# A state-space scan whose channels are worked in pairs: wider VectorE and GpSimd instructions, two pairs of PSUM banks, five preparatory steps moved to GpSimd

## The chip, the cores and the metric

The kernel runs on one core of a Trainium2 chip. The metric is the device time of one execution in microseconds (us), from the start of the program to its end. Engines are named as the profile does: PE is TensorE (PEld its weight loads), DVE is VectorE, ACT is ScalarE, POOL is GpSimd, SP is SyncE.

## What is computed

The reference is a chain of four blocks over a tensor x of 8 x 512 x 128: an attention block, a causal attention with a mixture of experts, a state-space block, and the causal attention with experts again. The change touches the state-space block alone. Cut to what matters:

```python
xz, gate = split(z @ W_in.T); xz = silu(xz)             # 256 inner channels
delta, b, c = params(xz)                                # 16 groups of 16 channels, 16 states
delta = softplus(delta); A = -exp(A_log)
deltaA = clip(delta * A, -10, 10); expA = exp(deltaA)
frac = where(abs(deltaA) < 1e-4, delta, (expA - 1) / (A + 1e-12))
Bu = frac * (b * u)                                     # u is xz
h_t = expA_t * h_(t-1) + Bu_t                           # over 512 tokens
y_t = sum over states of h_t * c_t
out = x + (y * silu(gate)) @ W_out.T
```

## The kernel before, in words

`space_scan` works through 8 batches of 512 tokens. The 256 inner channels are split into two halves `f` of 128; a half is 8 groups of 16 channels. The 128 partitions hold 8 groups x 16 states, so that one tile of 128 x 512 holds one channel of each group, for all states and tokens, and a half takes 16 such tiles, the "channels" j = 0 to 15. In all there are 8 x 2 x 16 = 256 of them.

For each channel j, TensorE spreads the channel's input over the states (`spread_channel`, L2038, from `stack`, into a PSUM bank u). VectorE multiplies it in place with `fb` = frac * b (`inputs`, L2262), and scans it along the tokens with `decay` (`scan`, L2270) into a buffer `st`. GpSimd multiplies the state with c (L2333) into a buffer `hc`, and TensorE sums over the states, four channels at a time (`sum_states`, L2048, set q of a half, in `y_ps`).

Rings set what may run ahead. Three PSUM banks hold u: `spread_channel` of channel j+3 waits for scan j. Four `st` buffers, eight `hc` buffers. PSUM has eight banks; the other five are two for z and one each for d, m and y.

The order on each engine is written out by hand, and each engine takes its instructions in that order, waiting on semaphores. The name of a wait is the step that it waits for:

- VectorE: inputs 0; then for each j: inputs j+1, scan j, and behind some j another step. Behind j = 5 the gate of the half before (L2277), behind j = 12 in the first half the sum onto the residual, `add` (L2282), and behind j = 7 to 15 the preparation of the next half: lost, log, softplus (delta), delta_a, small, frac, copy_predicated (`whole_delta`) and fb.
- TensorE: spread j, and behind some j another product. Behind 0 and 2 the sums of sets 2 and 3 of the half before; behind 3 `delta_of` the next half (L2004), behind 5 `c_of`, behind 8 and 12 the sums of sets 0 and 1 of this half, behind 12 also `b_of` (it writes the bank of delta, and so waits for softplus), behind 9, 11, 13 and 15 `stack_set` (L2029). In the first half of a batch `out` of the batch before stands behind 8 (L2056; it needs both gated halves) and `turn` behind 10 (L2064). `project` of the next batch (L1990) and `gate` (L1999) are at the border between the halves.
- ScalarE: the Silu, Exp, Ln and copies of the preparation, and the copies into `stack`.
- GpSimd: the product with c for each j, and `rest_of` and `third`, two differences of the preparation.

Two lines say how the ring binds TensorE to the scan, and which input VectorE takes ahead:

```python
pe.wait_ge(DS.sem, DS.at(i if PRIOR[j] >= 0 else i - 1, f"st{PRIOR[j] % GS}"))   # spread_channel
inputs(b, f, j + 1); scan(b, f, j)                                               # VectorE, for each j
```

Of the kernel before, what the change touches and what calls it, by code (L numbers as in the profile page):

```python
# [1917 lines left out]
def space_scan(nc, h, zt, wt, scratch):  # L1918
# [11 lines left out]
    HC, RING, STATES = 8, 3, 4  # L1930

    BANK = [j % RING for j in range(GS - 1)] + [1]
    PRIOR = [max((n for n in range(j - GS, j) if BANK[n % GS] == BANK[j])) for j in range(GS)]
    with Scope(nc, "ss") as sc:
        act_in = [sc.sb(f"in{i}", [P, S]) for i in range(2 * HALF)]
        a_neg, a_inv = sc.sb("a_neg", [P, 1]), sc.sb("a_inv", [P, 1])
# [5 lines left out]
        decay, fb, c_sb = ([sc.sb(f"{n}{f}", [P, S]) for f in range(HALF)] for n in ("decay", "fb", "c_sb"))  # L1942
        stack = [[sc.sb(f"stack{f}{q}", [STACK, S], BF16) for q in range(SETS)] for f in range(HALF)]
        st = [sc.sb(f"st{i}", [P, S]) for i in range(STATES)]
        hc = [scratch[:, i * NT:(i + 1) * NT, :].rearrange("p t d -> p (t d)") for i in range(HC)]
        gated = [sc.sb(f"gated{i}", [P, S]) for i in range(HALF)]
        yt = sc.sb("yt", [P, S])
        z_ps = [sc.ps(f"z{i}", [P, S]) for i in range(2)]
        d_ps, m_ps, y_ps = (sc.ps(f"{n}_ps", [P, S]) for n in "dmy")
        u_ps = [sc.ps(f"u{i}", [P, S]) for i in range(RING)]  # L1950
# [28 lines left out]
        with nc.Block() as block:  # L1979

            @block.tensor
            def _(pe):
# [4 lines left out]
                def project(b):  # L1987
                    for c in range(HALF):
                        pe.wait_ge(AG.sem, AG.at(b - 1, f"in{c}"))
                        pe.matmul(z_ps[c][:, :], w_in[:, c * P:(c + 1) * P], zt[:, b, :], start=True, stop=True)\  # L1990
                          .then_inc(*PI(f"z{c}"))

                def gate(b, c):

                    if c == 0:
                        pe.wait_ge(AW.sem, AW.at(b - 1, "yt"))
                    else:
                        pe.wait_ge(DW.sem, DW.at(b - 1, "add"))
                    pe.matmul(z_ps[c][:, :], w_in[:, (HALF + c) * P:(HALF + c + 1) * P], zt[:, b, :],  # L1999
                              start=True, stop=True).then_inc(*PG(f"z{c}"))  # L2000
# [32 lines left out]
                def spread_channel(b, f, j):  # L2033
# [3 lines left out]
                    pe.wait_ge(DS.sem, DS.at(i if PRIOR[j] >= 0 else i - 1, f"st{PRIOR[j] % GS}"))  # L2037
                    pe.matmul(u_ps[BANK[j]][:, :], spread[0:STACK, j % 4, :], stack[f][q][:, :], start=True, stop=True)\  # L2038
                      .then_inc(*PU(f"u{j}"))

                def sum_states(b, f, q):
# [4 lines left out]
                    pe.wait_ge(OH.sem, OH.at(i, f"hc{4 * q + 3}"))  # L2046
                    for n in range(4):
                        mm = pe.matmul(y_ps[32 * n:32 * (n + 1), :], gather[:, q, :], hc[(4 * q + n) % HC],  # L2048
                                       start=(q == 0), stop=(q == SETS - 1), skip_group_check=True)
                    mm.then_inc(*PY(f"y{q}"))  # L2050

                def out(b):
                    pe.wait_ge(DG.sem, DG.at(2 * b + 1, "gated"))
                    pe.wait_ge(AI.sem, AI.at(b + 1, "in0"))
                    for f in range(HALF):
                        mm = pe.matmul(z_ps[0][:, :], PACK_S.of(wt, "w_out")[:, f * D:(f + 1) * D], gated[f][:, :],  # L2056
# [11 lines left out]
                def batch(b, first, last):  # L2068
                    for f in range(HALF):
                        nxt = after(b, f)  # L2070
                        prepare = not (last and f)
                        for j in range(GS):
# [6 lines left out]
                            if f and not last and j == 0:  # L2079
                                project(b + 1)  # L2080
# [492 lines left out]
```

## Time and profile before

| | us |
|---|---|
| median of 3 runs | 2910.28 |
| lowest and highest | 2906.55, 2910.72 |
| the profiled execution, its own time | 2913.81 |
| its span, first to last instruction | 2912.1 |

The profiled execution took 1.7 us more than its span and is 3.5 us above the median. The mean granted clock of TensorE was 0.808 of full speed over the span.

How to read the rows below: a line of a timeline is the start in us from the span's start, the duration in us, the engine, the line of the kernel, the operation, out<-in and the count of instructions that were merged in it; in brackets stands the idle time of the engine before it and who ended it. A group of the view by line has busy us and mean ns of one instruction, then the idle time before them. Durations overlap a little at their ends where instructions of one engine follow each other without a gap, so the step from start to start is what counts.

### The profile page before, as it was taken

The page shows a single profiled execution, that of the slowest core. Times are in us where ns is not written, and L with a number is a line of the kernel's source. Part 1 is how long each engine was busy: PE and PEld are TensorE (multiplying, and loading weights), DVE is VectorE, ACT ScalarE, POOL GpSimd, SP SyncE. Part 2 cuts the span into 40 slices and gives each one's busy share as a digit, 9 for nine tenths or more (in the row PEclk, how much of TensorE's full clock was granted, in tenths as well). Part 3 has the DMA queues.
Part 4 walks back from the last instruction along what each step waited for, and adds up shares of the span by engine and source line. Part 5 has one row for each costly group of instructions (what it writes and reads, how often), then busy time and mean ns, then how long its engine had stood idle before and what let it go on. Part 6 is the DMA issues. An engine that isn't in the chain of part 4 may idle for free. (4 is left out here: it accounts for less than half of the span.)

```text
span 2912.1 us, 44043 instructions
## 1 busy us (share of the span) xinstructions
PE 2005.7 (69%) x10732; PEld 680.4 (23%) x10732; DVE 2075.6 (71%) x4301; ACT 1270.2 (44%) x1555; POOL 802.6 (28%) x992
## 2 busy tenths in 40 slices
PE   4479999998657888762226767676676578887622
PEld 2211222211222222242111111111123222222421
DVE  6647777788577878667258889898945777876671
ACT  5778999985432545400023333333223334554000
POOL 2200000000131323210225666666611313333102
PEclk8799999999777999855657677777688779998555
DMA  4332111210141111120300000000001411110203
GB/s 150 92 91 59 55 56 56 59 38 27 54 118 49 46 46 42 34 87 0 106 0 0 1 0 0 0 0 0 0 1 41 127 44 46 46 46 30 87 0 105
DMA packets 131987, 133.56 MB, mean 46 GB/s; under 512 B 18240, under 2 KB 120768, under 8 KB 131648
## 3 DMA queue, kind: packets, MB, share of 16 engines
q1 hardware_dynamic: 130624, 129.95, 15.4%
q0 software_dynamic: 1280, 2.62, 0.3%
q8 instruction: 38, 0.62, 0.1%
q14 instruction: 45, 0.37, 0.0%
HBM read 68.80 MB, written 57.02 MB: 43 GB/s over the span
## 5 line engine op out<-in xcount | busy, mean ns | idle before, releaser
L606 ACT ACTIVATE h_pr<-h_s 128x1024 f32<-128x1024 f32 x512 | 498.0, 1022 | 97.5 <-PE h_s L645 86.1
L945 ACT ACTIVATE layer_attn_pr<-layer_attn_s 128x1024 f32<-128x1024 f32 (+2 forms) x384 | 327.6, 881 | 341.3 <-PE layer_attn_s L995 340.9
L699 DVE TENSOR_REDUCE h_top<-h_m 128x1 f32<-128x512 f32 x512 | 333.3, 680 | 105.0 <-PE h_m L622 104.1
L2333 POOL TENSOR_TENSOR all_v<-ss_st,ss_c_sb 128x512 f32<-128x512 f32 x256 | 345.2, 1351 | 213.9 <-DVE ss_st L2270 212.5
L930 POOL TENSOR_SCALAR_AFFINE_SELECT layer_attn_pr<-layer_attn_pr 128x256 f32<-128x256 f32 (+1 forms) x384 | 185.5, 483 | 502.6 <-ACT layer_attn_pr L945 502.4
L1075 DVE CUSTOM_DVE_ANT_0 layer_attn_masked_m<-layer_attn_m,layer_attn_ramp 128x384 bf16<-128x384 f32 (+1 forms) x512 | 303.4, 614 | 20.1 <-PE layer_attn_m L967 13.0
L967 PE MATMUL layer_attn_m<-layer_attn_ks,layer_attn_qs 64*128 64x128 bf16 (+3 forms) x1024 | 283.2, 321 | 49.3 <-DVE layer_attn_top L1075 37.0
L2270 DVE TENSOR_TENSOR_SCAN ss_st<-ss_decay,ss_u 128x512 f32<-128x512 f32 x256 | 309.5, 1209 | 0.0
L658 PE MATMUL h_o<-h_pr,h_vq 128*32 128x512 f32 x2048 | 274.5, 608 | 0.5 <-ACT h_pr L606 0.5
L2038 PE MATMUL ss_u<-ss_stack,ss_spread 96*128 96x512 bf16 x256 | 117.4, 471 | 177.9 <-DVE ss_st L2270 177.8
L645 PE MATMUL h_s<-h_qs,h_ks 64*128 64x512 bf16 x1024 | 223.1, 386 | 6.9 <-ACT h_pr L606 5.6
L1071 DVE TENSOR_REDUCE layer_attn_top<-layer_attn_m 128x2 f32<-128x256 f32 (+1 forms) x256 | 142.9, 559 | 103.5 <-PE layer_attn_m L971 98.2
L2262 DVE TENSOR_TENSOR ss_u<-ss_fb,ss_u 128x512 f32<-128x512 f32 x256 | 174.0, 683 | 58.4 <-PE ss_u L2038 57.0
L1009 PE MATMUL layer_attn_o<-layer_attn_pr,layer_attn_vq 128*32 128x512 f32 (+3 forms) x2048 | 202.7, 469 | 4.3 <-POOL layer_attn_pr L930 4.0
L622 PE MATMUL h_m<-h_ks,h_qs 64*128 64x512 bf16 x512 | 190.9, 383 | 18.0 <-DVE h_top L699 17.5
L995 PE MATMUL layer_attn_s<-layer_attn_qs,layer_attn_ks 64*128 64x512 bf16 (+3 forms) x1024 | 178.9, 315 | 10.6 <-ACT layer_attn_pr L945 10.4
L587 POOL COPY h_vq<-all_v 128x128 f32<-128x128 f32 (+1 forms) x64 | 18.6, 293 | 526.4 <-PE h_o L658 526.4
L967 PEld LDWEIGHTS layer_attn_m<-layer_attn_ks,layer_attn_qs 64*128 64x128 bf16 x1024 | 85.9, 95 | 300.9 <-DVE layer_attn_top L1075 167.4
L645 PEld LDWEIGHTS h_s<-h_qs,h_ks 64*128 64x128 bf16 x1024 | 52.9, 93 | 257.9 <-ACT h_pr L606 224.2
L2048 PE MATMUL ss_y_ps<-all_v,space_wt_s 128*32 128x512 f32 x512 | 103.5, 894 | 5.7 <-POOL all_v L2333 4.7
L2169 ACT ACTIVATE ss_stack<-ss_m_ps 96x512 bf16<-96x512 f32 x64 | 37.8, 590 | 142.5 <-PE ss_m_ps L2029 142.5
L2038 PEld LDWEIGHTS ss_u<-ss_stack,ss_spread 96*128 96x128 bf16 x256 | 25.7, 102 | 312.7 <-DVE ss_st L2270 261.8
(347 smaller groups left out, 3061.5 us busy)
## 6 DMA issues: line engine op xcount, KB each, us to landing
layer_attn_qs<-stack_q SPq DMA_DIRECT2D x128, 98.0 KB
h_ks<-stack_k SPq DMA_DIRECT2D x128, 96.0 KB
stack_q<-heads_layer_q_part SPq DMA_DIRECT2D x96, 128.0 KB, 2.3
stack_k<-heads_layer_k_part SPq DMA_DIRECT2D x96, 128.0 KB, 2.3
layer_attn_ks<-stack_k SPq DMA_DIRECT2D x128, 96.0 KB
expert_planes<-layer_experts_in_zeros SPq DMA_DIRECT2D x16, 512.0 KB, 2.9
h_qs<-stack_q SPq DMA_DIRECT2D x64, 98.0 KB
stack_q<-heads_h_q_part SPq DMA_DIRECT2D x48, 128.0 KB, 2.3
```

The source lines that it names most:

```text
L606: act.activation(pr[2 * (p % 2) + p2][:, :, :], s_ps[p2][:, :, :], ACT.Exp, scale=1.0)\
L622: pe.matmul(m_ps[(g + n) % 2][:, :], qs[SECOND][q[1]][at, j // 2, qt * P:(qt + 1) * P], ks[SECOND][q[1]][at, j // 2, :], start=True, stop= ...
L645: mm = pe.matmul(s_ps[p2][:, par, :], ks[k][g][at, p2, kb * P:(kb + 1) * P], qs[k][g][at, p2, :], start=True, stop=True)
L658: mm = pe.matmul(o_of(g, c, k)[32 * j:32 * j + ONES, :], vq[parity(g, c, k)][:, kb, j, :], pr[2 * (p % 2) + j // 2][:, j % 2, :], start=(k ...
L699: dve.tensor_reduce(top[g % 2][:, j % 2, j // 2, qt:qt + 1], m_ps[(g + n) % 2][:, :], AX.X, ALU.max, negate=True).then_inc(m_read, 1)
L930: pool.affine_select(out=diag, in_=diag, compare_op=ALU.is_ge, fill=0.0, base=0, pattern=pattern, channel_multiplier=-1).then_inc(masked, 1)
L945: act.activation(pr_of(g, u)[:, :, 0:w], s_ps[u % 2][:, :, 0:w], ACT.Exp, scale=SCALE)\
L967: mm = pe.matmul(m[:, to:to + keys], qs[r][at, j // 2, qt * P:(qt + 1) * P], ks[r][at, j // 2, 0:keys], start=(k == 0), stop=not pair, ski ...
L1009: mm = pe.matmul(o_ps[g % 2][32 * j:32 * j + ONES, lo:S], vq[g % 2][:, kb, j, :], p, start=(kb == 0), stop=(kb == NT - 1), skip_group_chec ...
L1075: dve.tensor_tensor_reduce(out=masked_m[n % 2][:, 0:keys], in0=m[:, 0:keys], in1=ramp[:, S - keys:S], scale=-1.0, scalar=3e38, op0=ALU.add ...
L2270: dve.tensor_tensor_scan(out=st[j % STATES][:, :], data0=decay[f][:, :], data1=u_ps[BANK[j]][:, :], initial=0.0, op0=ALU.mult, op1=ALU.add ...
L2333: pool.tensor_tensor(hc[j % HC], st[j % STATES][:, :], c_sb[f][:, :], ALU.mult)\
```

## The change

Channels go in pairs n = 0 to 7. A pair's input takes two PSUM banks, and there are two such pairs (`RING` = 2) where there were three single banks; the z products share one bank. VectorE multiplies 128 x 1024 with `fb` repeated, and scans 1024 columns at once: `decay` has a second copy behind the first whose first column is zero, so that the second channel starts from nothing. GpSimd multiplies 128 x 1024 with c repeated. `st` has three pair buffers, `hc` four. Lost, log, delta_a, small and frac go from VectorE to GpSimd, behind the products of n = 2 to 6, and ScalarE takes over the subtraction of one in lost; on VectorE softplus stands behind n = 4, copy_predicated behind n = 6 and fb behind n = 7. On TensorE the gate products move behind j = 1 and 3 of the second half, and the first project product of the next batch behind j = 14 of the first half, the second to that half's end. The diff, cut to its core:

```diff
-    HC, RING, STATES = 8, 3, 4
-    BANK = [j % RING for j in range(GS - 1)] + [1]
+    HC, RING, STATES = 4, 2, 3
+    PAIRS = GS // 2
...
+        decay = [sc.sb(f"decay{f}", [P, 2, S]) for f in range(HALF)]
+        st = [sc.sb(f"st{i}", [P, 2, S]) for i in range(STATES)]
+        z_ps = sc.ps("z_ps", [P, S])
+        u_ps = [sc.ps(f"u{i}", [P, 2, S]) for i in range(RING)]
...
                 def project(b, c):
                     if c == 0:
+                        pe.wait_ge(DW.sem, DW.at(b - 2, "add"))
                     else:
+                        pe.wait_ge(AI.sem, AI.at(b, "in0"))
...
+                    n = j // 2
+                    if j % 2 == 0:
+                        pe.wait_ge(DS.sem, DS.at(i, f"st{n - RING}") if n >= RING else DS.at(i - 1, f"st{PAIRS - RING + n}"))
+                    pe.matmul(u_ps[n % RING][:, j % 2, :], spread[0:STACK, j % 4, :], stack[f][q][:, :], start=True, stop=True)\
...
-                    pe.wait_ge(OH.sem, OH.at(i, f"hc{4 * q + 3}"))
+                    pe.wait_ge(OH.sem, OH.at(i, f"hc{2 * q + 1}"))
...
                 def out(b):
                     pe.wait_ge(DG.sem, DG.at(2 * b + 1, "gated"))
-                    pe.wait_ge(AI.sem, AI.at(b + 1, "in0"))
+                    pe.wait_ge(AG.sem, AG.at(b, "in1"))
...
+                            if f and j in (1, 3):
+                                gate(b, j // 2, last)
+                            if not f and not last and j == 14:
+                                project(b + 1, 0)
...
+                        if not f and not last:
+                            project(b + 1, 1)
...
+                    act.activation(one[:, :], one[:, :], ACT.Identity, bias=minus[:, :]).then_inc(*AP("less"))
...
+                            act.activation(decay[f][:, 0, :], da[:, :], ACT.Exp)
+                            act.activation(decay[f][:, 1, 1:S], da[:, 1:S], ACT.Exp).then_inc(*AP("decay"))
...
+                for f in range(HALF):
+                    dve.memset(decay[f][:, 1, 0:1], 0.0)
+                dve.memset(minus[:, :], -1.0).then_inc(set_up, 1)
...
                 def softplus(b, f):
-                    dve.wait_ge(DP.sem, DP.at(2 * b + f, "log"))
+                    dve.wait_ge(OP.sem, OP.at(2 * b + f, "log"))
+                    dve.wait_ge(OP.sem, OP.at(2 * b + f - 1, "da"))
...
                 def whole_delta(b, f):
-                    dve.wait_ge(DP.sem, DP.at(2 * b + f, "frac"))
+                    dve.wait_ge(OP.sem, OP.at(2 * b + f, "frac"))
...
-                prepare = {7: (lost_part,), 8: (log,), 9: (softplus,), 11: (delta_a,), 12: (where_small,), 13: (fraction,), 14: (whole_delta,), 15: (fraction_b,)}
+                prepare = {4: (softplus,), 6: (whole_delta,), 7: (fraction_b,)}
...
+                    dve.wait_ge(PU.sem, PU.at(i, f"u{2 * n + 1}"))
+                    u = u_ps[n % RING][:, :, :]
+                    dve.tensor_tensor(u, fb[f][:, :].unsqueeze(1).to_broadcast([P, 2, S]), u, ALU.mult).then_inc(*DS(f"bu{n}"))
...
+                    dve.wait_ge(DS.sem, DS.at(i, f"bu{n}"))
+                    dve.wait_ge(OH.sem, OH.at(i, f"hc{n - STATES}") if n >= STATES else OH.at(i - 1, f"hc{PAIRS - STATES + n}"))
+                    dve.tensor_tensor_scan(out=flat(st[n % STATES]), data0=flat(decay[f]), data1=flat(u_ps[n % RING]),
+                                           initial=0.0, op0=ALU.mult, op1=ALU.add).then_inc(*DS(f"st{n}"))
...
+                        for n in range(PAIRS):
+                            if n + 1 < PAIRS:
+                                inputs(b, f, n + 1)
+                            scan(b, f, n)
+                            if n == 2 and f:
                                 gate(b, 0)
+                            elif n == 2 and not first:
                                 gate(b - 1, 1)
+                            if n == 5 and not f and not first:
                                 add(b - 1)
...
+                            pool.tensor_tensor(hc[n % HC], st[n % STATES][:, :, :],
+                                               c_sb[f][:, :].unsqueeze(1).to_broadcast([P, 2, S]), ALU.mult)\
+                                .then_inc(*OH(f"hc{n}"))
...
+                    pool.tensor_tensor(lost[:, :], one[:, :], soft[:, :], ALU.subtract).then_inc(*OP("lost"))
...
+                    pool.tensor_scalar(frac[:, :], decay[f][:, 0, :], 1.0, a_inv[:, :], ALU.subtract, ALU.mult)\
+                        .then_inc(*OP("frac"))
...
+                more = {1: (rest_of,), 2: (third, lost_part), 3: (log,), 4: (delta_a,), 5: (where_small,), 6: (fraction,)}
```

## Rows read from the trace of the kernel before

**Rows 1.** The page: busy time of each engine, share of the span, instructions.
```profile
PE 2005.7 (69%) x10732; PEld 680.4 (23%) x10732; DVE 2075.6 (71%) x4301; ACT 1270.2 (44%) x1555; POOL 802.6 (28%) x992
```

**Rows 2.** The scan's line: count, min/median/max ns, first and last start.
```profile
L2270 DVE TENSOR_TENSOR_SCAN ss_st<-ss_decay,ss_u x256: 1195/1209/1215, 1537.7 to 2116.3; 128x512 f32<-128x512 f32 x128
```

**Rows 3.** Windows, one batch: us, busy of PE, PEld, DVE, ACT, POOL, clock, DMA.
```profile
1683.00:1756.00 73.00, 50.89 (x156) 14.02 (x160) 64.52 (x82) 24.70 (x35) 46.31 (x36) 0.76 0.00 0
```

**Rows 4.** Timeline of VectorE: start us, us, engine, line, operation.
```profile
1686.36 0.67 DVE L2262 TENSOR_TENSOR ss_u<-ss_fb,ss_u 128x512 f32<-128x512 f32 x1
1686.94 1.21 DVE L2270 TENSOR_TENSOR_SCAN ss_st<-ss_decay,ss_u 128x512 f32<-128x512 f32 x1
1688.06 0.67 DVE L2262 TENSOR_TENSOR ss_u<-ss_fb,ss_u 128x512 f32<-128x512 f32 x1
```

**Rows 5.** Waits in the stage: us in total, times, longest us.
```profile
PEld ss_u L2038 <- DVE ss_st L2270: 261.8, 155, 5.4
DVE ss_u L2262 <- PE ss_u L2038: 56.4, 47, 3.1
```

**Rows 6.** Groups by line of VectorE: busy us, mean ns, idle before.
```profile
L1663 DVE TENSOR_TENSOR layer_route_low_hot<-layer_route_tie,all_wt 128x1024 f32<-128x1024 f32 x8 | 9.8, 1226 | 0.3
L1218 DVE TENSOR_TENSOR layer_prep_q_stay<-layer_prep_q_stay,layer_prep_q_swap 128x512 f32<-128x512 f32 x16 | 11.1, 692 | 0.5
```

**Rows 7.** Timeline of all engines: sum_states, a spread, VectorE's product behind it.
```profile
1699.39 1.94 PE L2048 MATMUL ss_y_ps<-all_v,space_wt_s 128*32 128x512 f32 x8
1701.26 0.45 PE L2038 MATMUL ss_u<-ss_stack,ss_spread 96*128 96x512 bf16 x1
1701.75 0.69 DVE L2262 TENSOR_TENSOR ss_u<-ss_fb,ss_u 128x512 f32<-128x512 f32 x1 [2.17 <-PE ss_u L2038]
```

**Rows 8.** Windows of 2 us: the granted clock is the number after POOL.
```profile
1696.00:1698.00 2.00, 2.00 (x3) 0.85 (x3) 2.00 (x4) 0.00 (x0) 1.74 (x2) 0.50 0.00 0
1702.00:1704.00 2.00, 1.17 (x12) 0.64 (x9) 2.00 (x3) 0.59 (x1) 0.36 (x1) 1.00 0.00 0
```

**Rows 9.** Timelines of TensorE: two spread products in a row.
```profile
1683.37 1.04 PE L2038 MATMUL ss_u<-ss_stack,ss_spread 96*128 96x512 bf16 x2 [0.68 <-DVE ss_st L2270]
...
1797.06 0.60 PE L2038 MATMUL ss_u<-ss_stack,ss_spread 96*128 96x512 bf16 x2
```

**Rows 10.** Timeline of GpSimd: two products with c in a row.
```profile
1692.27 2.49 POOL L2333 TENSOR_TENSOR all_v<-ss_st,ss_c_sb 128x512 f32<-128x512 f32 x2
```

**Rows 11.** Timelines of TensorE: out, sum_states and the spread behind them.
```profile
1695.69 3.77 PE L2056 MATMUL ss_z<-ss_gated,space_wt_s 128*128 128x512 f32 x4
...
1770.28 3.36 PE L2056 MATMUL ss_z<-ss_gated,space_wt_s 128*128 128x512 f32 x4
1773.57 1.06 PE L2048 MATMUL ss_y_ps<-all_v,space_wt_s 128*32 128x512 f32 x8
1774.57 0.39 PE L2038 MATMUL ss_u<-ss_stack,ss_spread 96*128 96x512 bf16 x1
```

**Rows 12.** Timeline of TensorE: turn, and project.
```profile
1775.44 0.60 PE L2064 MATMUL ss_z<-space_wt_s,ss_yt 128*128 128x128 f32 x4
...
1795.24 1.98 PE L1990 MATMUL ss_z<-all_zt,space_wt_s 128*128 x4
```

**Rows 13.** Timeline of TensorE: spread 12, (sum_states 1), b_of, spread 13.
```profile
1779.18 0.39 PE L2038 MATMUL ss_u<-ss_stack,ss_spread 96*128 96x512 bf16 x1 [1.60 <-DVE ss_st L2270]
...
1781.01 3.12 PE L2004 MATMUL ss_d_ps<-ss_in,space_wt_s 128*128 128x512 f32 x4
1783.97 0.38 PE L2038 MATMUL ss_u<-ss_stack,ss_spread 96*128 96x512 bf16 x1
```

**Rows 14.** Groups by line and form of GpSimd: busy us, mean ns, idle before.
```profile
L2333 POOL TENSOR_TENSOR all_v<-ss_st,ss_c_sb 128x512 f32<-128x512 f32 x256 | 345.2, 1351 | 213.9 <-DVE ss_st L2270 212.5
...
L930 POOL TENSOR_SCALAR_AFFINE_SELECT layer_attn_pr<-layer_attn_pr 128x512 f32<-128x512 f32 x128 | 81.4, 637 | 194.7 <-ACT layer_attn_pr L945 194.5
...
L2318 POOL TENSOR_TENSOR ss_rest<-ss_in,ss_part 128x512 f32<-128x512 f32 x16 | 18.5, 1155 | 9.8 <-ACT ss_part L2144 9.8
```

More of the change, by code:

```diff
@@ L1957, in space_scan @@
         DW = steps("dve_out", "add")
-        PP, AP = steps("pe_prep", "d c s0 s1 b s2 s3"), steps("act_prep", "p0 abs soft p1 one log c s0 s1 decay s2 s3")
-        DP, OP = steps("dve_prep", "lost log delta da small frac whole fb"), steps("pool_prep", "rest p2")
+        PP, AP = steps("pe_prep", "d c s0 s1 b s2 s3"), steps("act_prep", "p0 abs soft p1 one less log c s0 s1 decay s2 s3")
+        DP, OP = steps("dve_prep", "delta whole fb"), steps("pool_prep", "rest p2 lost log da small frac")
         PU, PY = steps("pe_spread", by_channel("u")), steps("pe_sum", by_set("y"))
-        DS = steps("dve_scan", "bu0 " + " ".join((f"bu{j + 1} " if j + 1 < GS else "") + f"st{j}" for j in range(GS)))
-        DG, OH = steps("dve_gated", "gated"), steps("pool_hc", by_channel("hc"))
+        DS = steps("dve_scan", "bu0 " + " ".join((f"bu{n + 1} " if n + 1 < PAIRS else "") + f"st{n}" for n in range(PAIRS)))
+        DG, OH = steps("dve_gated", "gated"), steps("pool_hc", " ".join(f"hc{n}" for n in range(PAIRS)))
         set_up = sc.sem("set_up")
@@ L2094, in batch @@
                                 stack_set(*nxt, (j - 9) // 2)
-                        if not f:
-                            for c in range(HALF):
-                                gate(b, c)
-                pe.wait_ge(set_up, 6)
-                project(0)
+                        if not f and not last:
+                            project(b + 1, 1)
+                pe.wait_ge(set_up, 7)
+                for c in range(HALF):
+                    project(0, c)
                 delta_of(0, 0)
@@ L2146, in prepare @@
                     act.wait_ge(PP.sem, PP.at(i, "d"))
[L2147 removed]
+                    act.wait_ge(OP.sem, OP.at(i - 1, "log"))
                     act.activation(soft[:, :], d_ps[:, :], ACT.Abs).then_inc(*AP("abs"))
@@ L2185, in batch @@
                             decay_and_stacks(*after(b, f))
+                        if not f and not last:
+                            project(b + 1)
                         if not f:
@@ new lines, in batch, with lost_part, log @@
+                            if not (last and f):
+                                for step in more.get(n, ()):
+                                    step(*after(b, f))
+                def lost_part(b, f):
+                    pool.wait_ge(AP.sem, AP.at(2 * b + f, "less"))
+                    pool.wait_ge(DP.sem, DP.at(2 * b + f - 1, "delta"))
+                    pool.tensor_tensor(lost[:, :], one[:, :], soft[:, :], ALU.subtract).then_inc(*OP("lost"))
+                def log(b, f):
+                    pool.wait_ge(OP.sem, OP.at(2 * b + f, "lost"))
+                    pool.wait_ge(AP.sem, AP.at(2 * b + f, "log"))
+                    pool.tensor_tensor(lost[:, :], logp[:, :], lost[:, :], ALU.subtract).then_inc(*OP("log"))
@@ L2342, in _ @@
+                pool.wait_ge(set_up, 5)
+                for n in sorted(more):
+                    for step in more[n]:
+                        step(0, 0)
                 batches(nc.gpsimd, batch)
```

140 lines of the change are left out of this document (53 added, 87 removed).

## The prediction, made before the change was run

> **What bounds the kernel now.** I read the page first: TensorE and VectorE are both busy about 70% of the span [rows 1], an average over stages with different limits, so the changed stage has to be read by itself. The scan's own line gives its length: the first scan starts at 1537.7 us and the last ends at 2116.3 + 1.2 = 2117.5 [rows 2]. That is 580 us for 16 halves (8 batches of two channel halves), 36.2 us a half. In a window of one batch VectorE is busy 64.5 of 73 us, TensorE 51, GpSimd 46, ScalarE 25 [rows 3]: VectorE is the bound here. The order of its instructions shows its beat: the product with fb starts 0.58 us before its scan, and the next product starts 1.12 us after the scan's start [rows 4], so a channel takes 1.70 us. The waits show the price of the ring: VectorE waits for a spread product 47 times, 56.4 us in all, or 3.5 us a half; TensorE waits for scans 155 times, 261.8 us, and that costs nothing so far [rows 5]. VectorE's own work is thus 36.2 - 3.5 = 32.7 us a half.
>
> Why are TensorE's waits free now? With three u buffers, channel j+3 needs scan j. VectorE asks for its input only after product j+2 and scan j+1, 1.7 us later, and TensorE works in that time. What the changed order does to this slack decides the case.
>
> **VectorE's own work after the change.** A product over 1024 columns took 1.226 us where one over 512 took 0.692 [rows 6]: each further 512 columns cost 0.53, so the pair's product has a pitch of 0.58 + 0.53 = 1.12. No row has a scan over 1024. If its 1.12 us is a fixed 0.05 and 2.1 ns a column, as a product's pitch is 0.05 and 1.04 ns a column, the pair's scan takes 2.19; if most were fixed and a column cost 1.04 ns, 1.66. I take 2.19, since the recurrence must wait for its own last result, and keep 1.66 for a rival. A half is then 8 x (1.12 + 2.19) = 26.5 us, and five steps of 512 columns in the first half of a batch (softplus, gate, add, copy_predicated, fb) at 0.58 give 29.4; the second half has no add: 28.8. Against 32.7 this saves 3.3 to 3.9 us a half: the halved count of instructions gives 16 x 0.05 = 0.8 of it, the five steps moved to GpSimd the rest.
>
> **What the ring of two pairs adds.** Pair n+2 goes into the bank pair that scan n reads. VectorE's order is inputs n+1, scan n, inputs n+2: it asks for inputs n+2 right behind scan n. The slack of 1.7 us is gone, and whatever TensorE must do from the end of scan n to the second product of the pair is idle time of VectorE. TensorE's queue is in order, so each longer step that stands between the two spreads of a pair, or is held by a step of VectorE just issued, is added. The next scan and input stand behind the wait, GpSimd and TensorE behind those. A hand-over between engines takes 0.04 to 0.05 us (spread's end 1701.71, product's start 1701.75 [rows 7]), and an engine that could have gone on gives up another 0.08 (a scan's start to start is 1.12, its duration 1.21 [rows 4]). TensorE's granted clock moves between its two levels here, 0.50 (1.2 GHz) from 1696 to 1698 and 1.00 (2.4 GHz) from 1702 [rows 8], so every step has two prices.
>
> By place in a half, after scan n:
> - Two spread products alone: 0.60 us at the high level, 1.04 at the low one [rows 9]. Idle 0.05 + 0.60 + 0.04 + 0.08 = 0.77, or 1.21. This is paid at inputs 2 and 3 in every half (0.55 more at inputs 2 of the second half, where gate and delta's product are before it), and at inputs 5 and 7 of second halves, where I take 1.0.
> - Inputs 1: sum_states of set 3 of the last half stands between spreads 2 and 3 and needs hc7, now one GpSimd product of 1024 columns after the last scan. Back to back two such products took 2.49 us, so 2.45 [rows 10]. From sum_states' start to VectorE's product it took 2.36 at the low level [rows 7]; at the high one 1.06 + 0.39 + 0.04 = 1.49 [rows 11]. VectorE is free after fb and inputs 0, 1.62 after the scan. Idle 2.54 + 2.36 - 1.62 = 3.3, or 2.4. TensorE has waited before it: I take 3.3 in first halves; in second ones project and gate come just before: 2.4.
> - Inputs 4: in first halves spread 8, then out of the last batch, which needs gate, the step after scan 2, then sum_states 0. Out starts 0.62 after the scan; from there to the end of spread 9 took 1775.0 - 1770.3 = 4.7 [rows 11]. Idle 0.62 + 4.7 + 0.08 - 0.58 = 4.8 (3.6 and 6.5 with all at the high or low level). Second halves have no out: 2.4.
> - Inputs 5: first halves have turn between, 0.60 [rows 12], so 0.05 + 0.3 + 0.60 + 0.39 + 0.12 = 1.5 at the high level and some 2.2 at the low: 1.7.
> - Inputs 6: spread 12, sum_states 1, b_of, spread 13. b_of needs delta, so softplus, which now stands right behind scan 4. The same chain took from 1779.2 to 1784.35, 5.2 us with the clock rising on the way [rows 13], hidden then by the ring. Idle 0.05 + 5.17 + 0.12 - 0.58 = 4.8 (3.3 with the steps at the high level, 6.4 at the low).
> - Inputs 7: in first halves project stands between spreads 14 and 15, held by add, the step behind scan 5. It takes 1.98 [rows 12] to 3.77 (as out, of the same size [rows 11]), 2.9 between. Idle 0.62 + 2.9 + 0.43 + 0.08 - 0.58 = 3.45 (2.5 and 4.5).
> - copy_predicated, behind scan 6: it waits for frac, which GpSimd computes after hc6, and hc6 needs scan 6 itself. Behind it in VectorE's queue stand scan 7, fb and the next half. Frac on GpSimd has no row. Its ends are a select of 512 columns with one tensor in, 0.64, and a difference of two tensors, 1.16 [rows 14]; the first is the nearest in operands, and I take it (0.5 us a half, 8 in all, to the other). Idle 2.45 + 0.64 + 0.09 + 0.08 = 3.3.
>
> Sum: first halves 3.3 + 0.8 + 0.8 + 4.8 + 1.7 + 4.8 + 3.4 + 3.3 = 22.9 idle and 29.4 of work, 52.3 us; second halves 2.4 + 1.3 + 0.8 + 2.4 + 1.0 + 4.8 + 1.0 + 3.3 = 17.0 and 28.8, 45.8. A batch takes 98.1 where it took 72.5.
>
> GpSimd's product deserves a second look. The row says 1.245 us for 512 columns of the product with c, back to back. The Trainium skill (GPSIMD Engine Reference, "Performance versus the Vector engine") gives about 2.6 cycles an element for two inputs at 1.2 GHz. By that figure 1024 columns would take an estimated 2.2 us, and 16 x 2 x 0.2 = 6 us would come off the sum. The row of this very product decides, and the page's is left out of it.
>
> **The other edits.** GpSimd's half is 8 x 2.45 + 4 x 1.16 + 3 x 0.64 = 26 us [rows 10, 14] of 46 to 52: no bound, and covered by VectorE's idle time; at 1.16 for each of the three, 28. The chains stay ahead: log ends about 3.7 us after scan 3, when scan 4 has still to end. Fewer hc and st buffers cost nothing, since a product is over three pairs on. ScalarE gains an Identity and a second exp, 1.2 us beside 25 busy of 73 [rows 3]; decay ends some 6 us after scan 4, and frac asks for it 8 or more later. If that cover went, each us would be one a half, 16 in all. The single z bank strings project and gate behind ScalarE's Silu at the end of a first half; VectorE's last two scans and the wait for frac hide it. The memsets come once. No DMA is changed.
>
> **The whole.** 8 x 98.1 = 785; the first half has no out, turn, add or earlier sums (about -8) and the last prepares nothing (-8); GpSimd's share of the prologue and the longer last product add about 3: 772 against 580, some +190 after rounding. The profiled execution took 2913.8 us, 1.7 more than its span and 3.5 above the median of the runs, 2910.3; on the median this gives 3100.
>
> **Rivals.**
> - TensorE mostly at the low level, as it has more gaps. Idle is then 28.8 and 20 us (the low ends above), with 2 for the gates: 58 + 51 a batch, +280, 3190. For it: gaps of 2 to 4 us before each step; both outs started low [rows 11]. Against: the clock came back to 1.00 behind out and sum_states [rows 8], and such chains stay. Chance 0.16.
> - Mostly at the high level: 18.1 and 14.2 idle, 47.5 + 43, +132, 3042. For it: project and the pair of spreads at 1797 ran high [rows 9, 12]; against: out and sum_states ran low, wholly or in part [rows 7, 11]. Chance 0.14.
> - The scan of 1024 takes 1.66: 16 x 8 x 0.53 = 68 off, 3032. Against: nothing in the rows suggests so large a fixed part. Chance 0.04.
> - Not slower: VectorE's own work sets the end, and TensorE's steps are over when a scan ends. Then only the hand-overs stay, 8 x 0.77 = 6.2 a half: 29.1 + 6.2 = 35.3 against 36.2, 16 x 0.9 = 14 off, 2896. It decides where all the longer idle times together stay under 1 us a half. For it: TensorE is idle 22 of 73 us [rows 3]. Against: b_of, out, project and frac each need what VectorE or GpSimd makes just before, so no free TensorE can start them earlier. The Trainium skill (VectorE: DVE Perf Modes, "The TRN2 errata") speaks for this side: the fixed cost falls between instructions, and a large tile pays it once. Chance 0.05.
>
> **How the numbers follow.** The sum itself has 0.61. Of the 0.05 not slower, 0.01 is put within the bound. The range takes in both clock rivals and frac's bounds, 3025 to 3195, and leaves out some 2 in 10. About 0.2%, 6 us, is what a measurement can tell from no change: faster 0.04, within it 0.01, slower 0.95.
>
> **What would show it.** In the changed trace VectorE's wait for the spread products should be the largest, some 250 us where 56 stood, every input paired with one at least 0.7 us long; copy_predicated should wait about 3.2 us for GpSimd 15 times; scans should take 2.27 each, 128 of them; the stage should last some 770 us. A stage under 580, or inputs 6 that start right behind softplus, would show the reading of the ring wrong; scans of 1.7 only that term.

## The result, and the profile after

The kernel took 2910.50 us before and 3144.95 us after (medians of four runs each on one chip; 2906.55 to 2915.93 and 3142.94 to 3147.55). The ratio is 1.0805, 95% interval 1.0785 to 1.0824: slower by 234.5 us, where +190 was forecast. The profiled execution took 3144.3 us with a span of 3142.6, 230.5 more than before.

The page's busy times come first; they answer to [rows 1].

```profile
PE 2037.6 (65%) x10732; PEld 682.5 (22%) x10732; DVE 2027.2 (65%) x3968; ACT 1289.2 (41%) x1587; POOL 886.4 (28%) x944
```

VectorE has less to do than before (2027 us for 2076), and GpSimd does only 84 us more. No engine became the bound: the 230 us are waiting. The view of one line, for the scan, says where. It answers to [rows 2].

```profile
L2262 DVE TENSOR_TENSOR_SCAN ss_st<-ss_decay,ss_u x128: 2261/2280/2282, 1545.8 to 2346.3; 128x1024 f32<-128x1024 f32 x128
```

From the first scan to the last one's end 2346.3 + 2.3 - 1545.8 = 802.8 us go by, 223 more than the 579.8 of before, and the first scan starts 8.1 us later. The two make 231, the whole change. A scan of 1024 columns takes 2.28 us. The waits of the stage (us in total, times, longest us) answer to [rows 5]:

```profile
POOL all_v L2325 <- DVE ss_st L2262: 353.5, 127, 6.3
PEld ss_u L2044 <- DVE ss_st L2262: 341.9, 105, 5.0
...
DVE ss_u L2253 <- PE ss_u L2044: 256.9, 110, 5.6
...
DVE ss_frac L2236 <- POOL ss_frac L2358: 74.2, 16, 6.1
...
DVE ss_delta L2230 <- POOL ss_lost L2340: 18.6, 1, 18.6
```

The largest totals belong to GpSimd and TensorE, which wait for the scan, and these cost nothing by themselves. VectorE's waits lie on the path: 256.9 us for spread products where 56.4 stood, and 74.2 for frac, where none was. TensorE waits for VectorE and VectorE for TensorE in the same stretch: the work is handed to and fro. VectorE's timeline through a first half, cut to the instructions that waited and a few more, shows at which input (start us, us, and the idle time with its cause in brackets):

```profile
1748.23 1.23 DVE L2253 TENSOR_TENSOR ss_u<-ss_fb,ss_u 128x1024 f32<-128x1024 f32 x1 [3.06 <-PE ss_u L2044]
1749.37 2.28 DVE L2262 TENSOR_TENSOR_SCAN ss_st<-ss_decay,ss_u 128x1024 f32<-128x1024 f32 x1
1752.35 1.23 DVE L2253 TENSOR_TENSOR ss_u<-ss_fb,ss_u 128x1024 f32<-128x1024 f32 x1 [0.70 <-PE ss_u L2044]
...
1765.82 1.23 DVE L2253 TENSOR_TENSOR ss_u<-ss_fb,ss_u 128x1024 f32<-128x1024 f32 x1 [5.35 <-PE ss_u L2044]
...
1771.22 1.23 DVE L2253 TENSOR_TENSOR ss_u<-ss_fb,ss_u 128x1024 f32<-128x1024 f32 x1 [1.98 <-PE ss_u L2044]
...
1774.56 0.67 DVE L2230 SCALAR_TENSOR_TENSOR ss_delta<-ss_d_ps,ss_lost 128x512 f32<-128x512 f32 x1
1779.86 1.23 DVE L2253 TENSOR_TENSOR ss_u<-ss_fb,ss_u 128x1024 f32<-128x1024 f32 x1 [4.64 <-PE ss_u L2044]
...
1785.58 1.23 DVE L2253 TENSOR_TENSOR ss_u<-ss_fb,ss_u 128x1024 f32<-128x1024 f32 x1 [1.73 <-PE ss_u L2044]
...
1793.52 0.73 DVE L2236 COPY_PREDICATED ss_frac<-ss_small,ss_delta 128x512 f32<-128x512 int32 x1 [4.52 <-POOL ss_frac L2358]
...
1797.14 1.23 DVE L2253 TENSOR_TENSOR ss_u<-ss_fb,ss_u 128x1024 f32<-128x1024 f32 x1
...
1830.26 1.23 DVE L2253 TENSOR_TENSOR ss_u<-ss_fb,ss_u 128x1024 f32<-128x1024 f32 x1 [5.42 <-PE ss_u L2044]
...
1846.37 1.23 DVE L2253 TENSOR_TENSOR ss_u<-ss_fb,ss_u 128x1024 f32<-128x1024 f32 x1
```

Those are inputs 1, 2, 4, 5, 6 and 7, copy_predicated, the next half's inputs 0, and inputs 6 and the end of that half. TensorE's timeline at inputs 6 shows what the 4.64 us are:

```profile
1774.69 0.61 PE L2044 MATMUL ss_u<-ss_stack,ss_spread 96*128 96x512 bf16 x1 [2.96 <-DVE ss_st L2262]
1775.23 1.94 PE L2054 MATMUL ss_y_ps<-all_v,space_wt_s 128*32 128x512 f32 x8
1777.10 2.50 PE L2008 MATMUL ss_d_ps<-ss_in,space_wt_s 128*128 128x512 f32 x4
1779.44 0.38 PE L2044 MATMUL ss_u<-ss_stack,ss_spread 96*128 96x512 bf16 x1
```

Spread 12 starts at the end of scan 4; then sum_states and b_of run before spread 13, and the product at 1779.86 needs both. GpSimd's timeline ahead of copy_predicated:

```profile
1789.08 2.34 POOL L2325 TENSOR_TENSOR all_v<-ss_st,ss_c_sb 128x1024 f32<-128x1024 f32 x1 [1.79 <-DVE ss_st L2262]
1791.41 2.01 POOL L2358 TENSOR_SCALAR ss_frac<-ss_decay,ss_a_inv 128x512 f32<-128x512 f32 x1
```

Product 6 waits for scan 6, frac follows the product, and VectorE stands from 1789.0 to 1793.5 with scan 7 behind it. Last, two windows, with the granted clock as the number after GpSimd's: the whole stage after, then before.

```profile
1516.00:2350.00 834.00, 445.51 (x1264) 115.35 (x1264) 480.84 (x328) 217.61 (x312) 462.13 (x240) 0.67 0.00 0
```

```profile
1516.00:2118.00 602.00, 412.86 (x1264) 113.80 (x1262) 528.71 (x662) 197.20 (x279) 378.73 (x288) 0.74 0.00 0
```

VectorE's busy time falls by 48 us there, and TensorE's rises by 33 for the same matmuls, since more of them ran at the lower level. VectorE's waits grew by 200.5 us for spreads and by 74.2 for frac; less the 48 us of work, that is 227, near the 231 by which the kernel got slower.

### The profile page after: what moved, and what is told of

The parts are those of the page before. It is cut to its first block and busy times, and to the rows that moved or that the text cites. A ratio compares the mean times of both kernels' runs of the same rounds, so it can differ in the third digit from the quotient of the medians.

```text
span 3142.6 us, 43228 instructions
## 1 busy us (share of the span) xinstructions
PE 2037.6 (65%) x10732; PEld 682.5 (22%) x10732; DVE 2027.2 (65%) x3968; ACT 1289.2 (41%) x1587; POOL 886.4 (28%) x944
## 5 line engine op out<-in xcount | busy, mean ns | idle before, releaser
L606 ACT ACTIVATE h_pr<-h_s 128x1024 f32<-128x1024 f32 x512 | 497.9, 1022 | 97.9 <-PE h_s L645 86.5
L2325 POOL TENSOR_TENSOR all_v<-ss_st,ss_c_sb 128x1024 f32<-128x1024 f32 x128 | 300.6, 2349 | 353.5 <-DVE ss_st L2262 353.5
L2253 DVE TENSOR_TENSOR ss_u<-ss_fb,ss_u 128x1024 f32<-128x1024 f32 x128 | 157.3, 1229 | 258.8 <-PE ss_u L2044 256.9
L2262 DVE TENSOR_TENSOR_SCAN ss_st<-ss_decay,ss_u 128x1024 f32<-128x1024 f32 x128 | 291.6, 2279 | 0.0
L587 POOL COPY h_vq<-all_v 128x128 f32<-128x128 f32 (+1 forms) x64 | 18.6, 293 | 526.8 <-PE h_o L658 526.7
L2054 PE MATMUL ss_y_ps<-all_v,space_wt_s 128*32 128x512 f32 x512 | 114.7, 985 | 35.7 <-POOL all_v L2325 35.4
```

Source lines behind the costliest of these rows:

```text
L606: act.activation(pr[2 * (p % 2) + p2][:, :, :], s_ps[p2][:, :, :], ACT.Exp, scale=1.0)\
L2262: dve.tensor_tensor_scan(out=flat(st[n % STATES]), data0=flat(decay[f]), data1=flat(u_ps[n % RING]), initial=0.0, op0=ALU.mult, op1=ALU.ad ...
L2325: pool.tensor_tensor(hc[n % HC], st[n % STATES][:, :, :], c_sb[f][:, :].unsqueeze(1).to_broadcast([P, 2, S]), ALU.mult)\
```

## The experiments

The theory: the ring of two pairs ends the slack, so that each long step of TensorE between the two spreads of a pair becomes waiting of VectorE, and frac behind GpSimd's product adds its own wait. Rivals: the pair itself is what costs (its wider instructions, the hand-over; the expectations call this W), or the five moved steps are (G). The ring is R. In the diffs below, lines are of the kernel after unless said otherwise.

**TensorE's steps behind the second spread of a pair.** Where scans 0 to 2 lose a wait that they had through the order, they get their own.

```diff
-    if j in (0, 2): sum_states(last half, ...)
+    if j in (1, 3): sum_states(last half, ...)
-    j == 14: project;  j == 8: out;  j == 10: turn;  j in (8, 12): sum_states;  j == 12: b_of
+    j == 15: project;  j == 9: out;  j == 11: turn;  j in (9, 13): sum_states;  j == 13: b_of
-    scan n < 3 waits for hc5, hc6, hc7 of the last half
+    scan n < 3 waits for hc6, hc7, hc5 of the last half
```

> The changed kernel with TensorE's longer steps moved behind the second spread of a pair (sums of sets 2 and 3 from j = 0, 2 to 1, 3; out and sum 0 from 8 to 9; turn from 10 to 11; sum 1 and b_of from 12 to 13; project from 14 to 15). Theory R (the ring of two pairs lays bare what TensorE does between the end of a scan and the second spread): inputs 1, 4, 6 and 7 lose most of their waits of 3 to 5 us, some 8 us a half, and the time falls by 100 to 160 us, to about 3015; the spread pairs alone still cost 0.7 to 1.1 each. Rival G (the steps moved to GpSimd set the half): no more than 20 us are won, 3125 or over. Rival W (wide instructions cost more by themselves): no change.

3012.74 us; 1.0349 of before [1.0332, 1.0366], so 132 us under the changed kernel. The waits, and VectorE's timeline at inputs 6:

```profile
DVE ss_u L2253 <- PE ss_u L2044: 124.9, 83, 4.5
DVE ss_frac L2236 <- POOL ss_frac L2358: 76.5, 16, 6.2
```

```profile
1778.63 1.23 DVE L2253 TENSOR_TENSOR ss_u<-ss_fb,ss_u 128x1024 f32<-128x1024 f32 x1 [0.55 <-PE ss_u L2044]
```

The waits for spread products fell by 132.0 us, all of the gain; inputs 6 waits 0.55 in the second half shown, where it waited 5.42, and in the first halves beside it not at all, where it waited 4.64. Some of it moved to the next input: in that half inputs 2 waits 3.18 for 0.70, and inputs 7 2.49 for 1.13. Frac's wait stays. The place of the long steps between the spreads is thus shown as the cause of about half the waits for spreads. The wider instructions are not dearer: after the change, scans and products keep VectorE busy for 291.6 + 157.3 = 448.9 us, before it for 309.5 + 174.0 = 483.5.

**da, small and frac back on VectorE** (lost and log stay on GpSimd), behind scans 4 and 5.

```diff
-    prepare = {4: (softplus,), 6: (whole_delta,), 7: (fraction_b,)}
+    prepare = {4: (softplus, delta_a), 5: (where_small, fraction), 6: (whole_delta,), 7: (fraction_b,)}
-    more = {1: (rest_of,), 2: (third, lost_part), 3: (log,), 4: (delta_a,), 5: (where_small,), 6: (fraction,)}
+    more = {1: (rest_of,), 2: (third, lost_part), 3: (log,)}
```

> The changed kernel with delta_a, small and frac back on VectorE (lost and log stay on GpSimd). Theory R: the wait of copy_predicated (4.5 us a half) goes, three steps of about 0.4 us come, and the prologue is some 5 us shorter: 50 to 60 us less, about 3090, with the waits for the spreads unchanged at about 257 us. Rival G: the time falls most of the way to 2910, below 2990.

3069.45 us; 1.0544 [1.0527, 1.0562]: 75 us under the changed kernel, 21 under the 3090 expected. The wait for frac is gone, but the waits for spreads weren't unchanged: they fell to 179.9, as the steps fill time in which VectorE waited. The steps themselves are dear: da and frac took 0.46 us each on VectorE before the change. The lines of this version, and that of frac before (busy us, mean ns):

```profile
L2235 DVE TENSOR_SCALAR ss_da<-ss_delta,ss_a_neg 128x512 f32<-128x512 f32 x16 | 30.9, 1932 | 1.8
...
L2243 DVE TENSOR_SCALAR ss_frac<-ss_decay,ss_a_inv 128x512 f32<-128x512 f32 x16 | 24.4, 1522 | 2.6 <-ACT ss_decay L2178 2.6
```

```profile
L2239 DVE TENSOR_SCALAR ss_frac<-ss_decay,ss_a_inv 128x512 f32<-128x512 f32 x16 | 7.3, 459 | 2.4 <-ACT ss_decay L2166 2.4
```

**Both together**, the two diffs above.

> Both edits at once on the changed kernel: TensorE's longer steps behind the second spread of a pair, and delta_a, small and frac back on VectorE. Alone the first won 132 us, the second 75. Theory R: the second won 77 us of waits for spreads, as VectorE's locked steps (1.9, 1.5 and 1.2 us a piece beside GpSimd's products) gave TensorE time; with the spreads' waits already at 125 us less is left, so 20 to 60 us more, 2955 to 2995. If the two were independent: 2938.

2972.95 us; 1.0209 [1.0184, 1.0235], with 84.9 us of waits for spreads. The two repairs add up only in part, and the pairs are still 2% slower than single channels.

**A ring of two in the kernel before**, with single channels and nothing moved.

```diff
-    HC, RING, STATES = 8, 3, 4
+    HC, RING, STATES = 8, 2, 4
```

> The kernel before with two u buffers in place of three, nothing else. Theory R: the same slack of 1.7 us is lost for single channels, each waits at least 0.5 us and the longer steps of TensorE come bare: VectorE's wait for the spreads grows from 56 us to 250 to 350 and the time to 3100 to 3230. Rivals G and W: within 40 us of 2910, as neither a pair nor a moved step is in it.

3086.02 us; 1.0595 [1.0577, 1.0612]. The waits:

```profile
DVE ss_u L2262 <- PE ss_u L2038: 206.0, 180, 3.8
```

This is under both ends that the theory gave, 3100 us and 250 us of waits, but 174 us are lost (2911.61 beside it) with nothing changed except one bank, 150 of them as waits for spreads: with single channels the depth of the ring is shown as a cause by itself.

**The pair's product into SBUF**, so that a u bank is free after the product and not after the scan. The scan then reads `decay` and `bx` from SBUF.

```diff
+        bx = [sc.sb(f"bx{i}", [P, 2, S]) for i in range(3)]
-    spread: pe.wait_ge(DS.sem, ... f"st{n - RING}" ...)
+    spread: pe.wait_ge(DS.sem, ... f"bu{n - RING}" ...)
-    dve.tensor_tensor(u, fb[f] ..., u, ALU.mult);            scan: data1=flat(u_ps[n % RING])
+    dve.tensor_tensor(bx[n % 3], fb[f] ..., u, ALU.mult);    scan: data1=flat(bx[n % 3])
```

> The changed kernel with the product of fb and u written to SBUF (three buffers) instead of in place, so that a bank pair is free after the product and not after the scan; TensorE's order is as changed. Theory R: the waits that are spreads alone (inputs 2, 3, and 5 and 7 of second halves) go, and sum 1 runs ahead of softplus, together 4 to 5.5 us a half; what b_of, out, project and hc7 hold stays: 3060 to 3090. The scan then reads two tensors from SBUF; if that slows GpSimd's products as two-input steps did before (1.27 to 1.63), inputs 1 and copy_predicated wait up to 1 us longer each, 30 us, so 3060 to 3120 in all. Rivals G and W: no gain.

3192.79 us; 1.0961 [1.0943, 1.098]. The expectation missed: slower than the changed kernel by 48. The ring's part came near it, as the waits for spreads fell by 61.0 us to 195.9, where 64 to 88 (4 to 5.5 a half) were expected. But the scans, busy for 291.6 us in the changed kernel, grew by 77.6:

```profile
L2264 DVE TENSOR_TENSOR_SCAN ss_st<-ss_decay,ss_bx 128x1024 f32<-128x1024 f32 x128 | 369.2, 2885 | 0.0
```

Softplus and copy_predicated also waited 28.9 us longer for GpSimd. The reason lies in two timelines, of VectorE and of GpSimd:

```profile
1768.38 1.19 DVE L2255 TENSOR_TENSOR ss_bx<-ss_fb,ss_u 128x1024 f32<-128x1024 f32 x1
1769.49 3.53 DVE L2264 TENSOR_TENSOR_SCAN ss_st<-ss_decay,ss_bx 128x1024 f32<-128x1024 f32 x1
...
1780.37 2.28 DVE L2264 TENSOR_TENSOR_SCAN ss_st<-ss_decay,ss_bx 128x1024 f32<-128x1024 f32 x1
```

```profile
1768.53 2.35 POOL L2327 TENSOR_TENSOR all_v<-ss_st,ss_c_sb 128x1024 f32<-128x1024 f32 x1 [2.23 <-DVE ss_st L2264]
1770.84 3.14 POOL L2312 TENSOR_TENSOR ss_rest<-ss_in,ss_part 128x512 f32<-128x512 f32 x1
```

A scan beside an idle GpSimd takes 2.28 us. The one issued at 1769.49, in the middle of GpSimd's product, ends at 1773.02, 2.14 after that product's end (1770.88), and so got almost all of its 2.28 only from there. GpSimd's difference behind the product, issued at 1770.84, in turn ends at 1773.98, 0.96 after the scan's end; alone it takes 1.16 [rows 14]. The two engines took turns by whole instructions. The Trainium skill (SBUF — State Buffer, "Who interferes with whom") says so: VectorE's second port pair is shared with GpSimd and locked for a whole instruction, and a VectorE instruction with two inputs in SBUF contends with a GpSimd instruction that reads there. These rows agree. The expectation had looked for the delay on GpSimd's products, which took 2.36 us for 2.35; it fell on the scan and on GpSimd's other steps. The scans of the change and those of single channels read u from PSUM, and keep their 2.28 and 1.21.

**frac one place earlier**, on GpSimd ahead of product 6, on top of the changed order on TensorE.

```diff
-    more = {..., 5: (where_small,), 6: (fraction,)}
+    more = {..., 5: (where_small, fraction)}
```

> The reordered kernel with frac, on GpSimd, ahead of the product of pair 6 instead of behind it. Theory R: copy_predicated then waits for small and frac (3.5 us) behind product 5 and not for product 6: its wait falls from 4.7 us to some 1.8, 16 times, 40 to 45 us less, about 2970. If the wait is set by decay on ScalarE instead, no change, 3010.

2986.77 us; 1.0256 [1.0232, 1.028]; 26 under the kernel with the order alone, 17 above the 2970 expected. VectorE's line of copy_predicated (busy us, mean ns, idle before):

```profile
L2236 DVE COPY_PREDICATED ss_frac<-ss_small,ss_delta 128x512 f32<-128x512 int32 x16 | 40.7, 2545 | 19.0 <-POOL ss_frac L2358 18.9
```

The wait fell from 76.5 to 18.9, but copy_predicated itself went from 0.73 to 2.55 us: it reads two tensors in SBUF and now stands beside product 6, as the scan above did. Half of the gain went there.

**Gate, delta and c later on TensorE**, on top of that.

```diff
-    gate behind j = 1 and 3 of the second half;  delta_of behind j = 3;  c_of behind j = 5
+    gate behind j = 1 and 5 of the second half;  delta_of behind j = 5;  c_of behind j = 7
```

> The reordered kernel with frac ahead of product 6, and delta_of behind j = 5, c_of behind 7, the second gate product behind 5. Theory R: inputs 2 stops waiting for sum 3, delta_of and gate in a row (3.2 us a half); with the shorter wait for frac it comes to 2930, between 2905 and 2960. What is left are the spread pairs by themselves, 0.55 to 1.13 us at some six places a half.

2953.55 us (2938.96 to 2964.77); 1.0147 [1.0097, 1.0196], within the range expected, with 86.9 us of waits for spreads left in the profiled execution of 2943.68. This is the fastest version with pairs that was run, and it is slower than before.

**Pairs alone**: all five steps on VectorE, behind scans 3 to 6 (fb stays behind 7). What stays of the change is the pairs with their ring, the one z bank, the new places of gate and project on TensorE, and ScalarE's two more steps.

```diff
-    prepare = {4: (softplus,), 6: (whole_delta,), 7: (fraction_b,)}
+    prepare = {3: (lost_part,), 4: (log, softplus), 5: (delta_a,), 6: (where_small, fraction), 7: (whole_delta, fraction_b)}
-    more = {1: (rest_of,), 2: (third, lost_part), 3: (log,), 4: (delta_a,), 5: (where_small,), 6: (fraction,)}
+    more = {1: (rest_of,), 2: (third,)}
```

> The changed kernel with all five preparatory steps back on VectorE (the subtraction of one stays on ScalarE): the pairs and their ring alone. Theory R: VectorE has 3 to 5 us a half of work back, but nothing waits behind product 6, and its extra steps give TensorE time: 3050 to 3110, close to the 3069 with three of them back. If the pairs and the moved steps had simply added up, with the moved steps worth -19 us as in the kernel before, it would be 3164.

3114.68 us; 1.0701 [1.0681, 1.0722], +203 (2911.63 beside it): 5 above the range expected.

**The five moved steps alone**, in the kernel before, with single channels and a ring of three (lost, log, da, small, frac behind products 6, 7, 9, 11 and 12; softplus, copy_predicated and fb stay behind scans 9, 14 and 15).

```diff
-    prepare = {7: (lost_part,), 8: (log,), 9: (softplus,), 11: (delta_a,), 12: (where_small,), 13: (fraction,), 14: (whole_delta,), 15: (fraction_b,)}
+    prepare = {9: (softplus,), 14: (whole_delta,), 15: (fraction_b,)}
+    more = {2: (rest_of,), 4: (third,), 6: (lost_part,), 7: (log,), 9: (delta_a,), 11: (where_small,), 12: (fraction,)}    # GpSimd
```

> The kernel before (single channels, three u buffers) with only the five preparatory steps on GpSimd and the Identity on ScalarE. It parts the moved steps from the pairs. VectorE loses some 3.5 us of work a half; GpSimd gets 16 x 1.27 + 2 x 1.16 + 2 x 1.26 + 5.5 = 31 us a half, close to the 36 of before, with 8 us of it between channels 6 and 12. Theory R (the ring is the cause): within 40 us of the time before, 2870 to 2940. Rival G (the moved steps cost the 235 us): over 3000.

2891.32 us; 0.9918 [0.9894, 0.9943]: faster than before by 19 (2910.74 beside it). The waits of VectorE for spreads and for frac there:

```profile
DVE ss_u L2243 <- PE ss_u L2038: 47.2, 41, 2.7
...
DVE ss_frac L2226 <- POOL ss_frac L2346: 11.8, 8, 6.2
```

So the pairs cost 203 without the moved steps, the moved steps gain 19 alone, and on top of the pairs the same steps cost 30. VectorE's lines of the kernel with pairs alone tell why (busy us, mean ns, idle before):

```profile
L2275 DVE TENSOR_TENSOR ss_u<-ss_fb,ss_u 128x1024 f32<-128x1024 f32 x128 | 157.2, 1229 | 210.6 <-PE ss_u L2044 208.9
L2252 DVE TENSOR_SCALAR ss_frac<-ss_decay,ss_a_inv 128x512 f32<-128x512 f32 x16 | 39.1, 2442 | 3.2 <-ACT ss_decay L2178 3.2
L2244 DVE TENSOR_SCALAR ss_da<-ss_delta,ss_a_neg 128x512 f32<-128x512 f32 x16 | 19.6, 1228 | 0.0
...
L2234 DVE TENSOR_TENSOR ss_lost<-ss_logp,ss_lost 128x512 f32<-128x512 f32 x16 | 10.7, 668 | 1.3 <-ACT ss_logp L2166 1.3
L2229 DVE TENSOR_TENSOR ss_lost<-ss_one,ss_soft 128x512 f32<-128x512 f32 x16 | 10.7, 668 | 15.2 <-ACT ss_one L2165 15.2
...
L2248 DVE TENSOR_SCALAR ss_small<-ss_da 128x512 int32<-128x512 f32 x16 | 6.4, 401 | 0.0
```

Moving the five takes 39.1 + 19.6 + 10.7 + 10.7 + 6.4 = 86.5 us of work off VectorE; in return its waits for spreads grow by 48.0 (208.9 to 256.9) and 74.2 of waits for frac come. That is +35.7 where the spans of the two profiled executions differ by 34.6 (3108.0 to 3142.6). Work taken off an engine that waits comes back as waiting. The same five steps kept VectorE busy for only 48.2 us in the kernel before, so some 38 of the 203 us are not the ring's waits, which grew by 152 (56.4 to 208.9): they are steps that got dearer beside GpSimd's longer products.

**Four steps on GpSimd, frac on ScalarE**, with single channels: the best that was seen, made from the last one. Its frac is computed as decay x 1/A - 1/A, with the two operations in another order.

```diff
-    pool.tensor_scalar(frac[:, :], decay[f][:, :], 1.0, a_inv[:, :], ALU.subtract, ALU.mult)
+    act.activation(frac[:, :], decay[f][:, :], ACT.Identity, bias=n_inv[:, :], scale=a_inv[:, :])    # n_inv = -a_inv, behind decay
```

> The kernel before with four preparatory steps on GpSimd and frac on ScalarE, as decay times 1/A plus -1/A (the order of the two operations of frac is changed by this), behind decay. GpSimd is relieved of 2.0 us a half and copy_predicated of a wait for it. With four steps and frac on GpSimd it was 2891. Theory: GpSimd's chain from da to frac was what was late there, so 10 to 25 us more are won, 2865 to 2882; if VectorE's own work sets the half by then, under 5 us.

2872.14 us; 0.9868 [0.9848, 0.9887], within the range expected: 39 us under the kernel before (2911.63 beside it) and, by the medians, 8.7% under the changed one. Copy_predicated and its wait in the version with frac on GpSimd, then in this one:

```profile
L2226 DVE COPY_PREDICATED ss_frac<-ss_small,ss_delta 128x512 f32<-128x512 int32 x16 | 24.4, 1526 | 11.8 <-POOL ss_frac L2346 11.8
```

```profile
L2232 DVE COPY_PREDICATED ss_frac<-ss_small,ss_delta 128x512 f32<-128x512 int32 x16 | 11.4, 712 | 4.1 <-POOL ss_small L2346 4.1
```

The reason expected, a late chain on GpSimd, was the smaller part: the waits fell by 7.7 us, and copy_predicated itself by 13.0, as it now comes just ahead of GpSimd's product (1736.85 and 1737.02 us in one half). There the product is what waits: two in a row take 3.01 us for 2.50.

A third pair of banks for u was not tried, since all eight banks of PSUM are in use, and neither was another order of VectorE's inputs.

## Why the prediction was right in its mechanism, and 45 us short

**The ring.** The reading held: the spread waits are the largest of VectorE's, 256.9 us where some 250 were named, and every input but the first of a half starts at least 0.70 us late in the batch shown. Without one bank, single channels lose their slack too (+174), and with the long steps out of the pair's way 132 of the 234 us lost come back. So the side "not slower" falls. The moved steps, which that side could still have had, gain 19 alone, but not beside pairs.

**VectorE's own work.** A scan takes 2.28 us, so the rival of 1.66 is out, and the pair's pitch came as worked out: 1.14 from product to scan, against 1.12. Not in the sum was the step from fb to inputs 0, 0.81 us (1796.33 to 1797.14) for 0.58.

**The idle times by place**, in us, with 0.08 added to the bracket as the prediction did:

| | 1 | 2 | 3 | 4 | 5 | 6 | 7 | copy_predicated |
|---|---|---|---|---|---|---|---|---|
| first half, predicted | 3.3 | 0.8 | 0.8 | 4.8 | 1.7 | 4.8 | 3.45 | 3.3 |
| measured | 3.1 | 0.8 | 0.8 | 5.4 | 2.1 | 4.7 | 1.8 | 4.6 |
| second half, predicted | 2.4 | 1.3 | 0.8 | 2.4 | 1.0 | 4.8 | 1.0 | 3.3 |
| measured | 3.1 | 0.8 | 0.8 | 2.7 | 1.2 | 5.5 | 1.2 | 4.6 |

The halves took 53.2 and 49.2 us (1743.94 to 1797.14 to 1846.37; the middle batches repeat both within 0.1) for 52.3 and 45.8, so a batch 4.3 more, 34 in eight: 3.3 a batch by the table, and 1.0 of work, half of it the step from fb to inputs 0. Three steps of the sum were mis-sized:

- Frac on GpSimd. I put it between a select at 0.64 and a difference at 1.16 and took the lower as nearest in operands. It took 2.01, outside both: a tensor_scalar with two operations on one tensor was no cheaper than a difference of two, but 1.7 times as dear. The wait is 1.3 longer in each half, 21 us in all, and the bound was no bound. The lines of GpSimd (busy us, mean ns):

```profile
L2358 POOL TENSOR_SCALAR ss_frac<-ss_decay,ss_a_inv 128x512 f32<-128x512 f32 x16 | 32.1, 2007 | 0.1
L2346 POOL TENSOR_SCALAR ss_da<-ss_delta,ss_a_neg 128x512 f32<-128x512 f32 x16 | 32.0, 1997 | 2.5 <-DVE ss_delta L2230 0.9
...
L2352 POOL TENSOR_SCALAR ss_small<-ss_da 128x512 int32<-128x512 f32 x16 | 23.9, 1496 | 1.5 <-POOL ss_da L2346 0.2
L2325 POOL TENSOR_TENSOR all_v<-ss_st,ss_c_sb 128x1024 f32<-128x1024 f32 x128 | 300.6, 2349 | 353.5 <-DVE ss_st L2262 353.5
```

- The project block at inputs 7 of the first half. I priced four matmuls, but the change puts only one of the two projects between the spreads. It went the other way, 1.6 us too many in each batch, and hid 13 us of the other errors, which is luck. The price of gate and delta's product at inputs 2 of second halves, where no such wait came, hid another 0.5 us a batch.
- TensorE's level. Inputs 1 and 6 of second halves and inputs 4 of first ones came 0.6 to 0.7 above my values, with the chains run partly at the lower level (out took 3.78 us at inputs 4, b_of 3.29 at inputs 6, sum_states 1.94 at inputs 1); the granted clock of the stage is 0.67 where it was 0.74. Neither clock rival came about as a whole: 3145 lies midway between the sum's 3100 and the 3190 of the low level, but these places give only some 2.0 of the 4.3 us that a batch took longer.

The rest is the prologue: the first scan starts 8.1 us later, where I allowed 3 for it and the tail together. With the 34 that makes 39 of the 40 by which the span missed; on the medians it is 45, as the profiled execution of before lay 3.5 above its median. Softplus waits 18.6 us for lost, now a chain on GpSimd, once. The version with frac on ScalarE starts its first scan at 1538.0, 0.3 after that of before.

GpSimd's product of a pair took 2.35, under my 2.45. The Trainium skill's (GPSIMD Engine Reference, "Performance versus the Vector engine") 2.6 cycles an element, by which I had estimated 2.2, is a little under that row. From 512 columns, 1.245 back to back [rows 10], to 1024 the product grew by 1.10 us, which at 1.2 GHz is an estimated 2.6 cycles an element: the Trainium skill's figure agrees for each further element, and what my estimate left out is a fixed part of some 0.14 us.

## What to carry to other kernels

Before work is made coarser to save the fixed part of instructions, ask what depth the ring has left in PSUM: here some 0.05 us an instruction was saved, and 1.7 us of slack at each step was lost. The way to find it was to list what the producer must do between the end of the consumer's step and the next thing it asks for. Work taken off an engine that waits need not be gained, and a step moved to a slower engine is to be priced by a row of its own kind of instruction, or with a bound well above the nearest rows. When a wait cannot be removed, put the producer's other work behind the last piece that the consumer needs: that alone gave back 132 of the 234 us lost.

## What the runs showed of the hardware

VectorE's instructions with two inputs in SBUF and GpSimd's took turns by whole instructions: a scan of 2.28 us became 3.53 when it was issued inside GpSimd's product, copy_predicated 0.73 became 2.55, and GpSimd's difference 1.16 became 3.14. Not only those with two tensors were slower: da, a tensor_scalar on one, took 0.46 us on VectorE before the change, 1.23 in the kernel with pairs alone and 1.93 in the one with da, small and frac back. Where one operand lay in PSUM, the scans of the changed kernel stayed between 2.26 and 2.28 us. On GpSimd a tensor_scalar of 128 x 512 with two operations and a scalar for each partition took 2.0 us, and with one operation and a constant, to int32, 1.50; which of these differences costs was not tried.
